# A two-layer graph kernel: the sum over k moved from GpSimd adds to VectorE multiply-adds, with shifted loops and an earlier split of y

**Profiler page.** The page is one execution under the profiler, slowest core; times in us unless marked ns, Lnnn a source line. Parts: engine busy times, 40 slices in busy tenths (PEclk is TensorE's granted clock), DMA queues, the critical chain, the costliest instruction groups (busy, mean ns, idle before and its releaser), DMA issues.

```text
span 739.4 us, 10583 instructions
## 1 busy us (share of the span) xinstructions
PE 697.1 (94%) x3090; PEld 563.0 (76%) x3090; DVE 544.5 (74%) x718; ACT 378.8 (51%) x485; POOL 256.5 (35%) x214
## 2 busy tenths in 40 slices
PE   3987999999999999999999999999799899999997
PEld 2766888788778878877887887788578668888885
DVE  6899565965666586566658657565988889999996
ACT  4756642543363254336325433642575367877774
POOL 3266007503900750390085049008636910000000
PEclk9999999999999999999999999999999999999999
DMA  8929552445154244515514451583589699999960
GB/s 289 351 79 338 170 171 87 144 150 188 48 182 169 83 153 154 175 57 184 169 72 165 146 171 58 192 288 115 177 289 379 216 303 408 400 383 391 381 252 29
DMA packets 53507, 150.81 MB, mean 204 GB/s; under 512 B 5088, under 2 KB 17408, under 8 KB 53360
## 3 DMA queue, kind: packets, MB, share of 16 engines
q1 hardware_dynamic: 51984, 145.77, 56.6%
q0 software_dynamic: 1504, 4.81, 1.7%
HBM read 144.27 MB, written 6.29 MB: 204 GB/s over the span
## 4 chain that ended last, share of the span: by engine, by line
PE 75%; DVE 13%; issue 4%; ACT 3%; POOL 3%; DMA 1%; DVEq 0%; POOLq 0%; SPq 0%; ACTq 0%
PE bank L797 23%; PE bank L799 22%; PE bank L798 22%; DVE adj_lo L585 7%; DVE normed L632 2%; PE bank L853 2%; POOL psums L382 2%; PE bank L842 2%; ACT adj_hi L419 1%; PE bank L839 1%; PE bank L840 1%; PE bank L867 1%; DVE act_lo L641 1%; DMA adj_raw<-adj_t 1%; POOL psums L378 1%
## 5 line engine op out<-in xcount | busy, mean ns | idle before, releaser
L585 DVE TENSOR_TENSOR adj_lo<-adj_raw,adj_hi 128x1024 fp32r<-128x1024 f32 x208 | 284.3, 1391 | 60.7 <-ACT adj_hi L419 55.5
L419 ACT ACTIVATE adj_hi<-adj_raw 128x1024 fp32r<-128x1024 f32 x160 | 168.9, 1061 | 175.1 <-PE bank L799 168.3
L797 PE MATMUL bank<-adj_hi,h_hi 128*128 128x512 f32 x512 | 206.4, 403 | 10.7 <-DVE adj_lo L585 6.4
L799 PE MATMUL bank<-adj_hi,h_lo 128*128 128x512 f32 x512 | 201.6, 394 | 0.0
L798 PE MATMUL bank<-adj_lo,h_hi 128*128 128x512 f32 x512 | 200.6, 392 | 0.0
L672 DVE TENSOR_TENSOR prod<-bank,node 128x512 f32<-128x512 f32 x128 | 85.2, 689 | 63.9 <-PE bank L799 60.1
L797 PEld LDWEIGHTS bank<-adj_hi,h_hi 128*128 128x128 f32 x512 | 97.0, 190 | 37.1 <-DVE h_lo L754 5.6
L797 PE MATMUL bank<-adj_hi,x_hi 128*128 128x512 f32 x256 | 103.6, 405 | 19.7 <-POOL x_lo L339 12.3
L799 PEld LDWEIGHTS bank<-adj_hi,h_lo 128*128 128x128 f32 x512 | 96.8, 189 | 21.8
L798 PEld LDWEIGHTS bank<-adj_lo,h_hi 128*128 128x128 f32 x512 | 97.2, 190 | 19.6
L382 POOL TENSOR_TENSOR psums<-psums,prod 128x512 f32<-128x512 f32 x64 | 103.6, 1619 | 5.5
(11 more groups left out here) (90 smaller groups left out, 705.0 us busy)
## 6 DMA issues: line engine op xcount, KB each, us to landing
adj_raw<-adj_t SPq DMA_DIRECT2D x208, 512.0 KB, 4.2
more_raw<-adj_t SPq DMA_DIRECT2D x48, 512.0 KB, 6.3
y<-x SPq DMA_DIRECT2D x8, 256.0 KB, 8.1
prod<-x SPq DMA_DIRECT2D x8, 256.0 KB, 9.4
x_kept<-x_new POOLq DMA_DIRECT2D x8, 256.0 KB, 2.5
node_b_kept<-node_b_new POOLq DMA_DIRECT2D x8, 256.0 KB, 3.0
x<-x_kept SPq DMA_DIRECT2D x8, 256.0 KB, 4.1
node_b<-node_b_kept SPq DMA_DIRECT2D x8, 256.0 KB, 4.6
```

Source lines behind the costliest of these rows:

```text
L419: nc.scalar.activation(adj_hi[:, c % RING, :], adj_raw[:, c % RAW_RING, :], ACT.Copy).then_inc(hi_ready, 1)
L585: nc.vector.tensor_tensor(adj_lo[:, c % RING, :], adj_raw[:, c % RAW_RING, :] if raw is None else raw, adj_hi[:, c % RING, :].bitcast(F32) ...
L797: nc.tensor.matmul(acc, hi, right_hi, start=start, stop=False)
L799: return nc.tensor.matmul(acc, lo, right_hi, start=False, stop=stop)
```

**Starting point.**

| what | value |
|---|---|
| time, median of 3 | 741.25 us |
| profiled execution, its own time / span | 741.12 / 739.4 us |
| busy over the span: PE, DVE, ACT, POOL | 697.1, 544.5, 378.8, 256.5 us |
| from 165 to 220 us (first pass): PE, DVE, POOL busy | 54.09, 35.85, 25.60 of 55 us |
| from 510 to 560 us (the opening starts): PE, DVE, POOL busy | 43.12, 43.82, 26.46 of 50 us |
| from 560 to 610 us (rest of the opening): PE, DVE, POOL busy, clock | 44.78, 41.99, 30.66 of 50 us, 0.97 |
| from 610 to 660 us (second pass): PE, DVE, POOL busy | 50.00, 46.03, 0.00 of 50 us |
| mean of one adj_lo subtraction: from adj_raw, from more_raw (second pass only) | 1391, 1226 ns |
| one GpSimd addition of 128x512: L382, L378 | 1619, 1375 ns |
| DMA moved, 610 to 660 us | 395 GB/s |

**Reference program.**

```python
    h = jnp.maximum(_layernorm(x, axis=-1), 0.0)
    x = x + _L0_gnn_ref(h, L0_gnn_x2, adj, adj, ...)
    h = jnp.maximum(_layernorm(x, axis=-1), 0.0)
    x = x + _L1_gnn_ref(h, adj, L1_gnn_W1, L1_gnn_W2, L1_gnn_b)
    return x
...
        def _cxin_conv(x, a, eps, W, b):
            ax = a @ x
            h = ax + (1.0 + eps[0]) * ax
            for i in range(L):
                h = jax.nn.relu(h @ W[i].T + b[i])
            return h
        out1 = _cxin_conv(x1, G1, eps1, W1, b1)
        out2 = _cxin_conv(x2, G2, eps2, W2, b2)
        merged = jnp.concatenate((out1, out2), axis=1)
        return merged @ Wm.T + bm
...
        node = h @ W1
        hw = jnp.einsum('nc,kcf->nkf', h, W2)
        x = jnp.einsum('nk,nkf->nf', node, hw)
        x = adj @ x
        x = x + node @ b
        return jax.nn.relu(x)
```

**Patch.** GpSimd no longer adds anything up and no longer splits parts of y; it only issues the two stores of each block. VectorE multiplies the first bank of a tile straight into psums and adds the other three by four multiply-adds of 128 columns each, then does the two closing additions. The loops of ScalarE and VectorE over a block begin at its chunk 3 and run through chunk 2 of the next, so the copies of the accumulators stand at a block's start and the last weighings after those three chunks; the pair banks go three to a chunk at chunks 10 to 15 where they went four to a chunk at 11 to 14. Of y, the first six pieces are split during the last block of the first pass, all on ScalarE and VectorE.

```diff
-FIRST_PASS = {"mlp": (1, 2, 3), "merge": 5, "turn": 8, "aux": 10, "pair": lambda n: 11 + n // 4}
+FIRST_PASS = {"mlp": (1, 2, 3), "merge": 5, "turn": 8, "aux": 9, "pair": lambda n: 10 + n // 3}
 SECOND_PASS = {"mlp": (2, 4, 6), "merge": 8, "turn": 12, "aux": 14, "pair": lambda n: 15 + n // 2}
...
-    y_pieces_at = [0, 1] + [2 * g - 1 for g in range(2, BLOCKS - 1)] + [2 * LATE, 2 * LATE + 2]
-    pool_pieces = range(2, BLOCKS - 1)
-    vector_pieces = [n for n in range(len(y_pieces)) if n not in pool_pieces]
+
+
+    EARLY_PIECES = BLOCKS - 2
+    y_early_at = [2 * n + 6 for n in range(EARLY_PIECES)]
+    y_late_at = [5, 2 * LATE, 2 * LATE + 2]
...
-        prod = sb("prod", [P, QUARTERS, QK, D])
+        staged = sb("staged", [P, QUARTERS, BLOCK])
...
-            def sum_tile(b, j):
-
-                banks = b * BANKS + j * QUARTERS + 1
-                steps = (b * TILES + (j + 1)) * SUM_STEPS
-                pool.wait_ge(prod_done, banks + 2)
-                pool.wait_ge(sum_step, steps)
-                nc.gpsimd.tensor_tensor(psums[:], prod[:, 0], prod[:, 1], ALU.add).then_inc(sum_step, 1)
-                for q in range(2, QUARTERS):
-                    pool.wait_ge(prod_done, banks + q + 1)
-                    pool.wait_ge(sum_step, steps + q - 1)
-                    nc.gpsimd.tensor_tensor(psums[:], psums[:], prod[:, q], ALU.add).then_inc(sum_step, 1)
-                pool.wait_ge(sum_step, steps + QUARTERS - 1)
-                nc.gpsimd.tensor_tensor(psums[:, 0:2], psums[:, 0:2], psums[:, 2:4], ALU.add).then_inc(sum_step, 1)
-                pool.wait_ge(sum_step, steps + QUARTERS)
-                nc.gpsimd.tensor_tensor(y[:, bass.ds(b * TILES + j, 1), :], psums[:, 0:1], psums[:, 1:2],
-                                        ALU.add).then_inc(sum_step, 1)
-
-            def keep_and_sum(b):
+                pool.wait_ge(x0_stored, b * 16 + 16)
+                pool.wait_ge(node_b_stored, b * 16 + 16)
+                nc.gpsimd.tensor_tensor(pool_spare[:], pool_spare[:], pool_spare[:], ALU.add).then_inc(kept, 1)
+
+            nc.gpsimd.memset(pool_spare[:], 0.0).then_inc(kept, 1)
+            with pool.Fori(0, BLOCKS) as b:
                 keep(b)
-                for j in range(TILES):
...
-            def y_lo_part(n):
-                pool.wait_ge(y_hi_ready, n + 1)
-                t = y_pieces[n]
-                nc.gpsimd.tensor_tensor(y_lo[:, t, :], y[:, t, :], y_hi[:, t, :].bitcast(F32),
-                                        ALU.subtract).then_inc(pool_y_lo_ready, 1)
-
-            with pool.Fori(0, BLOCKS - 1) as b:
-                keep_and_sum(b)
-            for n in pool_pieces:
-                y_lo_part(n)
-            keep_and_sum(BLOCKS - 1)
...
-                sc.wait_ge(sum_step, (b * TILES + 1) * SUM_STEPS)
+                sc.wait_ge(bank_weighed, b * BANKS + 1)
+                sc.wait_ge(kept, b + 1)
...
             def node_work(b, at):
-                return plan([(LAG - 1, lambda: take_acc(b, 0)), (LAG - 1, lambda: take_acc(b, 1))]
-                            + [(LAG + at["mlp"][n], lambda n=n: mlp_relu(b, n)) for n in range(LAYERS)]
+                return plan([(LAG + at["mlp"][n], lambda n=n: mlp_relu(b, n)) for n in range(LAYERS)]
                             + [(LAG + at["merge"] + 1, lambda: root(b + len(BATCHES))),
                                (LAG + at["turn"], lambda: take_turned(b)),
                                (LAG + at["aux"], lambda: take_aux(b))])
...
-            with sc.Fori(0, BLOCKS - 1) as b:
+            def y_hi_part(n):
+                t = y_pieces[n]
+
+                sc.wait_ge(y_ready, t.stop + 1)
+                sc.wait_ge(chunk_used, (BLOCKS - 1) * CHUNKS + t.stop // PER_CHUNK)
+                nc.scalar.activation(y_hi[:, t, :], y[:, t, :], ACT.Copy).then_inc(y_hi_ready, 1)
+
+            def take_accy(b, parity, chunks):
+
+                sc.wait_ge(chunk_used, chunks)
+                nc.scalar.activation(act_f32[:, parity, :], acc_y[parity][:], ACT.Copy).then_inc(accy_out, 1)
+
+            def first_pass_block(b, early):
+
+                take_acc(b, 0)
+                take_acc(b, 1)
                 work = node_work(b, FIRST_PASS)
-                for c in range(CHUNKS):
+                for c in range(LAG, CHUNKS + LAG):
                     adj_hi_part(b + 1, c)
+                    if c in early:
+                        y_hi_part(early.index(c))
                     for step in work.get(c, []):
                         step()
 
-            def y_hi_part(n):
-                t = y_pieces[n]
-
-                sc.wait_ge(sum_step, (t.stop + 1) * SUM_STEPS)
-                sc.wait_ge(chunk_used, (BLOCKS - 1) * CHUNKS + t.stop // PER_CHUNK)
-                nc.scalar.activation(y_hi[:, t, :], y[:, t, :], ACT.Copy).then_inc(y_hi_ready, 1)
-
-            def take_accy(b, parity, chunks):
-
-                sc.wait_ge(chunk_used, chunks)
-                nc.scalar.activation(act_f32[:, parity, :], acc_y[parity][:], ACT.Copy).then_inc(accy_out, 1)
-
+            for c in range(LAG):
+                adj_hi_part(1, c)
+            with sc.Fori(0, BLOCKS - 2) as b:
+                first_pass_block(b, [])
+            first_pass_block(BLOCKS - 2, y_early_at)
+
+            take_acc(BLOCKS - 1, 0)
+            take_acc(BLOCKS - 1, 1)
             work = node_work(BLOCKS - 1, SECOND_PASS)
-            for at in range(2 * CHUNKS):
+            for at in range(LAG, 2 * CHUNKS):
                 adj_hi_part(BLOCKS, at)
-                if at in y_pieces_at:
-                    y_hi_part(y_pieces_at.index(at))
+                if at in y_late_at:
...
-                ve.wait_ge(sum_step, (b * TILES + 1) * SUM_STEPS)
+                ve.wait_ge(kept, b + 1)
...
-                ve.wait_ge(sum_step, (b * TILES + j) * SUM_STEPS + max(q, 1))
-                coef = node[:, j, q * QK:(q + 1) * QK].rearrange("p (k o) -> p k o", o=1).to_broadcast([P, QK, D])
-                nc.vector.tensor_tensor(prod[:, q], pair_acc[q][:].rearrange("p (k f) -> p k f", k=QK), coef,
-                                        ALU.mult).then_inc(prod_done, 1)
-
-            def node_work(b, at, end):
-                return plan([(LAG, lambda: act_lo_part(b, 0))]
-                            + [(LAG + at["mlp"][n], lambda n=n: act_lo_part(b, n + 1)) for n in range(LAYERS - 1)]
+
+                ve.wait_ge(bank_weighed, b * BANKS + n + 1)
+                products = pair_acc[q][:].rearrange("p (k f) -> p k f", k=QK)
+                if q == 0:
+                    ve.wait_ge(y_ready, b * TILES + j + 1)
+                    coef = node[:, j, 0:QK].rearrange("p (k o) -> p k o", o=1).to_broadcast([P, QK, D])
+                    nc.vector.tensor_tensor(psums[:], products, coef, ALU.mult).then_inc(bank_weighed, 1)
+                else:
+                    for k in range(QK):
+                        done = nc.vector.scalar_tensor_tensor(psums[:, k, :], products[:, k, :],
+                                                              node[:, j, q * QK + k:q * QK + k + 1], psums[:, k, :],
+                                                              ALU.mult, ALU.add)
+                    done.then_inc(bank_weighed, 1)
+                if q == QUARTERS - 1:
+                    ve.wait_ge(bank_weighed, b * BANKS + n + 2)
+                    nc.vector.tensor_tensor(psums[:, 0:2], psums[:, 0:2], psums[:, 2:4],
+                                            ALU.add).then_inc(psums_halved, 1)
+                    ve.wait_ge(psums_halved, b * TILES + j + 1)
+                    nc.vector.tensor_tensor(y[:, bass.ds(b * TILES + j, 1), :], psums[:, 0:1], psums[:, 1:2],
+                                            ALU.add).then_inc(y_ready, 1)
+
+            def node_work(b, at):
+                return plan([(LAG + at["mlp"][n], lambda n=n: act_lo_part(b, n + 1)) for n in range(LAYERS - 1)]
                             + [(LAG + at["merge"], lambda: add_residual(b)),
                                (LAG + at["merge"] + 2, lambda: scale_x0(b)),
                                (LAG + at["turn"], lambda: h2t_lo_part(b))]
-                            + [(min(LAG + at["pair"](n), end), lambda n=n: weigh(b, n)) for n in range(BANKS)])
-
-            nc.vector.memset(spare[:, 1:2], 0.0).then_inc(prod_done, 1)
+                            + [(LAG + at["pair"](n), lambda n=n: weigh(b, n)) for n in range(BANKS)])
...
-            with ve.Fori(0, BLOCKS - 1) as b:
-                work = node_work(b, FIRST_PASS, CHUNKS - 1)
-                for c in range(CHUNKS):
-                    adj_lo_part(b + 1, c)
-                    for step in work.get(c, []):
-                        step()
-
...
+            def first_pass_block(b, early):
+                act_lo_part(b, 0)
+                work = node_work(b, FIRST_PASS)
+                for c in range(LAG, CHUNKS + LAG):
+                    adj_lo_part(b + 1, c)
+                    if c in early:
```

(108 more changed lines are left out.)

**Forecast.** The prediction took TensorE to bound the kernel, with only its idle time to win: 5 us at six block boundaries plus 6 us in the second pass's opening, about 11 us, giving 730.5 us, range 724 to 738.

**After the run.** Faster: a run takes 3.1% less time than it did.

The changed kernel takes 718.28 us (median of 4 runs, 717.85 to 719.40) against 741.05 us before: a ratio of 0.9693, 95% interval 0.9676 to 0.9709. The gain is 22.8 us. 10.6 us were forecast, and the forecast range began at 724 us.

A forecast was written before the change was run, and what follows sets the result against it.

The forecast's parts named there:

- only its idle time can be won: Whole kernel: TensorE bounds it, so a gain can come only from its waits, not from its busy time.
- The boundary term: First-pass block boundaries: TensorE's stalls go, about 0.9 us each, minus 5 us over six boundaries.
- The reason given for the boundary: First pass: GpSimd falls silent, adj_lo returns from 1.43 to 1.23 us, 3 us per block, so boundary stalls go.
- What GpSimd's adds do to VectorE: First pass: adj_lo on VectorE takes 1.43 us, and should take 1.23 us once GpSimd is silent.
- The cost of the multiply-adds: VectorE's pair stage: 0.29 us each; a four-bank tile costs 5 us instead of 2.8, some 9 us more per block.
- The way to a slower end: Pair stages: multiply-adds from PSUM cost 0.4 us or more, VectorE falls behind, near 748 us; chance of slower 0.06.
- The opening of the second pass: Second pass's start: early split removes 4.3 us and part of another 6.3; 6 us won of 12 idle.
- 66 us of VectorE work against TensorE's 63: Second pass's opening: VectorE has about 66 us of work against TensorE's 63 and becomes the limit.

**Why the prediction was wrong.**

The direction and the place were right: the waits at the block boundaries (where TensorE goes from the last chunk of one block to the first chunks of the next) and some of those at the start of the second pass went, and VectorE carried the extra work. The size was wrong by a factor of two: 10.6 us forecast, 22.8 us measured. The main cause is the new order of the work. Changed one after another on the chip, three parts make up the gain: the addresses of tensors, above all of the weights x2_hi and x2_lo, 7.1 us (740.73 to 733.67 us); the order (loops shifted by three chunks, spread pair banks, early split of y) 12.4 us more (to 721.25 us); the move of the sum off GpSimd 3.0 us more (to 718.28 us). The 0.3 us that are left lie between two medians of the kernel before, 741.05 and 740.73 us.

**The step that failed most: "only its idle time can be won".** The forecast took TensorE as bound by a fixed cost per matmul, and so put its busy time at nothing to win. That cost was not fixed. The new 4-byte tile pool_spare pushed on all tensors behind it, x2_hi and x2_lo among them, the weights of half of the first pass's chunk matmuls; by the declarations they went from 32 modulo 64 to a multiple of 64. The step between 512-column matmuls went from 230.6 to 227.1 ns in the mean. The kernel before with nothing but an unused 4-byte tile added took 733.67 instead of 740.73 us; the changed kernel with a second such tile, which undoes the move, took 725.17 instead of 718.28; with x2_hi and x2_lo alone put back to 32 modulo 64 (and two tensors that TensorE does not read) it took 726.23. So this is a side effect of a declaration, not of the change's idea, and that the time fell by it was luck. It could have been seen: TensorE's timeline before has steps of about 234 ns among the x2 matmuls without any wait, and 226.8 ns in the second pass. The Trainium skill, "SBUF — State Buffer", section "Operand start alignment", asks only that an operand start at a multiple of its element size, and says of its runs that "This is about legality, not speed". All addresses here obey that rule; the speed differs by 7 us.

**The boundary term was mis-sized: minus 5 us forecast, 10.4 us measured.** With the addresses already moved, a block period (from one block's merge to the next) is 63.48 us; with the new order it is 61.75 us, so a boundary gave 1.73 us and not 0.9. The 0.9 came from the rows of waits, and these undercount. A row counts from the modelled end of the matmul before, about 390 ns after its start, while the next one would have started after 230 ns; and the first step after a restart is longer. TensorE's timeline before, at the waits for adj_lo and for act_lo of one boundary (the bracket is the idle time that the row counts):

```profile
326.95 0.40 PE L799 MATMUL bank<-adj_hi,x_lo 128*128 128x512 f32 x1
327.64 0.49 PE L797 MATMUL bank<-adj_hi,h_hi 128*128 128x512 f32 x1 [0.29 <-DVE adj_lo L585]
327.97 0.40 PE L798 MATMUL bank<-adj_lo,h_hi 128*128 128x512 f32 x1
...
333.56 0.39 PE L840 MATMUL bank<-act_hi,square_lo 128*128 128x512 f32 x1
334.56 0.50 PE L842 MATMUL bank<-act_lo,square_hi 128*128 128x512 f32 x1 [0.62 <-DVE act_lo L641]
334.90 0.39 PE L839 MATMUL bank<-act_hi,square_hi 128*128 128x512 f32 x1
```

At the wait for act_lo two steps take 1.34 us where two ordinary ones take 0.46: the stop costs 0.88 us, and the row says 0.62. At the wait for adj_lo they take 1.02 us, so it costs 0.56, and the row says 0.29. Together they come to 1.44 us, against 0.91 in the rows. The other 0.3 us of the 1.73 arose only with the moved addresses: TensorE's stream became faster and VectorE's work did not, and the wait for act_lo is listed there at 0.93 us a time.

**The reason given for the boundary was only partly right.** The forecast let the stalls go because GpSimd falls silent and adj_lo returns to 1.23 us. It did return (1222 ns). But in the changed kernel with the sums put back on GpSimd, adj_lo is at 1396 ns and the period is 61.75 us all the same. The order is what frees the boundary. Before, VectorE had four products and then four adj_lo parts in a row to finish before act_lo:

```profile
322.63 2.75 DVE L672 TENSOR_TENSOR prod<-bank,node 128x512 f32<-128x512 f32 x4 [2.80 <-PE bank L799]
325.29 8.35 DVE L585 TENSOR_TENSOR adj_lo<-adj_raw,adj_hi 128x1024 fp32r<-128x1024 f32 x4
333.56 1.55 DVE L641 TENSOR_TENSOR act_lo<-act_f,act_hi 128x512 fp32r<-128x512 f32 x2
```

In the changed kernel three adj_lo parts of the next block are made between the last weighings (VectorE's work on the pair banks), and act_lo follows these directly. With the pair banks packed as before and the loops still shifted the period is 62.18 us, so the shift gives 1.3 and the spread 0.4 of the 1.73 us.

**What GpSimd's adds do to VectorE was read rightly, and is small.** Four adj_lo parts take 8.35 us in that row, 2.1 each, while GpSimd adds, against 1.22 us when it is silent. The Trainium skill, "SBUF — State Buffer", section "Who interferes with whom", says that a VectorE instruction with two SBUF inputs contends with a GpSimd instruction that reads SBUF; the trace agrees with these numbers. For this kernel it is worth at most the 3.0 us of the moved sum.

**The cost of the multiply-adds held, and so did the warning about them.** 0.29 us was estimated; twelve take 3.64 us in the changed kernel, 0.30 each. The way to a slower end exists, not by their price but by their place: with the sum moved to VectorE and the old order kept the kernel takes 758.62 us, 25.0 us over the kernel before with moved addresses. TensorE waits 3.4 us at a boundary for the next block's adj_lo, and behind one such wait the granted clock stood at 0.50 and twelve steps took 2.4 us longer than usual.

**The opening of the second pass came out about as forecast.** 6 us were counted. Between the last two merges, a stretch that holds the last boundary and the opening's start, 64.93 became 58.68 us: 0.8 of it by the addresses (64.11 us with these alone), 3.4 by the order (60.74 us) and 2.1 by the move of the sum; no run changes the early split alone. 0.5 us was lost again up to the end. That is some 5 us net. The forecast's 66 us of VectorE work against TensorE's 63 stand in no row, but VectorE does become the limit: from 540 to 563 us of the changed kernel it works without a listed pause, and adj_lo makes TensorE wait up to 2.7 us.

**What to carry to other kernels.**

Before a bound engine's instructions are taken as a fixed cost, compare the start-to-start step of one form between stages and operands. Where it differs with nothing waiting, move the operands' addresses by an unused tile and measure; and when two versions of a kernel are compared, a new small tile ahead of the operands is a change of its own (here 7.1 of 22.8 us). Cost a stall by start-to-start gaps, not by the idle time in the rows of waits. Extra work on a loaded engine is harmless where it stands behind parts that its consumer already has in hand, and expensive where it stands in front of them: here a shift of the loop decided that.

**What the runs showed of the hardware.**

- fp32r matmuls (fp32r is the type of the split parts) of 512 columns follow one another after 227 ns in the changed kernel, and after 232 to 234 ns where x2_hi and x2_lo, their weights, stand at 32 modulo 64 (233.7 before, 232.4 in the changed kernel with the addresses put back, 232.9 with x2 alone moved). The h matmuls between them slow down too, with nothing of theirs moved (231.6 ns with x2 alone moved). It is no rule for all weights: pair products with weights at 32 modulo 64, away from the x2 matmuls, step at 226 to 227 ns. The weight loads' own durations show nothing (191 to 192 ns before and after), so by which way x2's place delays the stream stays open. Only 0 and 32 modulo 64 were run.
- A restart of TensorE after a wait costs, beyond the listed idle time, the overlap that is lost (about 0.16 us) and about 0.1 us of a longer first step.
- After TensorE stood idle for 3.4 us the granted clock was 0.50, and 512-column steps took 427 ns instead of 227.
